# Reading the strips in memory order in the involution's channel reduction

**Profiler page.** One profiled execution on the slowest core, in us unless ns is written; L12 is line 12 of the kernel. 1 busy time (PEld: TensorE's weight loads), 2 busy tenths in 40 slices (PEclk: granted clock), 3 DMA queues, 4 the chain that ended last, 5 costly groups with the idle time before them and its releaser, 6 DMA issues.

```text
span 2765.3 us, 79196 instructions
## 1 busy us (share of the span) xinstructions
PE 2443.3 (88%) x34045; PEld 1948.4 (70%) x34045; DVE 1717.9 (62%) x2320; ACT 1452.6 (53%) x1834; POOL 485.9 (18%) x468
## 2 busy tenths in 40 slices
PE   2198989957997698689999999999899998999998
PEld 1177777745665444368888888888788887787887
DVE  4655555585887634457666766673666763664663
ACT  1033333365776404456666666663566663664663
POOL 2433544402331019610000000001100001000000
PEclk9599999998999999989999999999999999999999
DMA  5011111109000129854554454445333335454211
GB/s 191 27 43 41 49 34 50 42 3 265 14 3 2 47 107 325 311 115 103 116 115 105 105 116 114 102 87 152 69 68 66 61 62 114 56 59 87 30 28 37
DMA packets 173466, 243.46 MB, mean 88 GB/s; under 512 B 46309, under 2 KB 110151, under 8 KB 170503
## 3 DMA queue, kind: packets, MB, share of 16 engines
q1 hardware_dynamic: 160807, 184.70, 29.6%
q0 software_dynamic: 12448, 55.58, 6.3%
HBM read 176.21 MB, written 105.07 MB: 102 GB/s over the span
## 4 chain that ended last, share of the span: by engine, by line
PE 53%; DMA 3%; DVE 1%; ACT 1%; issue 0%; SPq 0%; POOL 0%; DVEq 0%; POOLq 0%
PE psZ L1690 37%; PE psC L1670 13%; PE psZ L1714 3%; DMA area<-ufreq 2%; DVE Y L1811 1%; PE psT L1703 1%; DMA xo<-spill 1%; ACT Y L1767 1%; SPq L1577 0%; SPq L1575 0%; SPq L1574 0%; POOL area L1645 0%; POOL out_x L1641 0%; ACT zT L1784 0%; ACT area L1776 0%
## 5 line engine op out<-in xcount | busy, mean ns | idle before, releaser
L1811 DVE SCALAR_TENSOR_TENSOR Y<-psC,scales,Y 128x1024 f16<-128x1024 f32 x768 | 976.7, 1283 | 458.4 <-ACT Y L1767 458.3
L1690 PE MATMUL psZ<-Y,M 128*128 128x256 f16 x9216 | 1169.8, 275 | 0.0
L1767 ACT ACTIVATE Y<-psC,scales 128x1024 f16<-128x1024 f32 (+2 forms) x864 | 879.5, 1020 | 513.0 <-PE psC L1670 482.3
L1690 PEld LDWEIGHTS psZ<-Y,M 128*128 128x128 f16 x9216 | 867.9, 96 | 148.9
L1670 PE MATMUL psC<-F,area 128*128 128x64 f16 (+2 forms) x6144 | 482.2, 223 | 56.2 <-DMA area<-ufreq 26.6
L1670 PEld LDWEIGHTS psC<-F,area 128*128 128x128 f16 (+1 forms) x6144 | 363.7, 99 | 123.4 <-DVE Y L1811 51.9
L670 ACT ACTIVATE win<-psX 100x1024 f32<-100x1024 f32 x128 | 131.0, 1023 | 216.5 <-PE psX L610 216.5
L781 DVE COPY wide<-psW 100x1024 f32<-100x1024 f32 x128 | 152.2, 1219 | 38.5 <-PE psW L598 36.8
L610 PE MATMUL psX<-weights,strip 128*100 128x128 f32 x1024 | 142.6, 284 | 24.3 <-issue 13.5
L610 PEld LDWEIGHTS psX<-weights,strip 128*100 128x100 f32 x1024 | 114.7, 134 | 37.4 <-issue 22.9
L1632 POOL DMA_DIRECT2D ufreq<-ufreq x42 | 21.0, 499 | 604.4 <-PE psC L1670 604.4
(11 more groups left out here) (222 smaller groups left out, 2404.7 us busy)
## 6 DMA issues: line engine op xcount, KB each, us to landing
area<-ufreq SPq DMA_DIRECT2D x84, 512.0 KB
ufreq<-shared SPq DMA_DIRECT2D x48, 512.0 KB, 5.6
area<-ufreq SPq DMA_DIRECT2D x168, 128.0 KB
ufreq<-ufreq POOLq DMA_DIRECT2D x42, 512.0 KB, 4.2
filt_rows<-filt SPq DMA_DIRECT2D x12, 1152.0 KB
F<-filt_rows SPq DMA_DIRECT2D x48, 288.0 KB
X<-in_x SPq DMA_DIRECT2D x4, 2048.0 KB, 16.5
mats<-mt SPq DMA_DIRECT2D x16, 512.0 KB, 3.3
```

The costliest lines, as they stand in the source:

```text
L1690: last = nc.tensor.matmul(psZ[:, s, 0:COLS], M[:, mh, kq], bass.AP(Y, first, [[8 * YP, P], [across, 2], [XS, 2], [2, XS // 2]]), start=(kq ...
L1767: nc.scalar.activation(dst, src, ACT.Copy, scale=scales[:, 0:1]).then_inc(y_hi, 1)
L1811: nc.vector.scalar_tensor_tensor(out=low, in0=src, scalar=scales[:, 0:1], in1=high, op0=ALU.mult, op1=ALU.subtract).then_inc(y_lo, 1)
```

**Old kernel.**

| what | value |
|---|---|
| time, median of 3 runs | 2764.14 us (2763.86 to 2764.71) |
| the profiled execution: its time, its span | 2767.05 us, 2765.3 us |
| TensorE (PE) matmul busy, share of the span | 2443.3 us, 88% |
| TensorE weight load (PEld) | 1948.4 us, 70% |
| VectorE (DVE) | 1717.9 us, 62% |
| ScalarE (ACT) | 1452.6 us, 53% |
| GpSimd (POOL) | 485.9 us, 18% |
| first and last start of the matmuls of line 587 | 127.8 us, 519.0 us |
| mean granted TensorE clock | 0.954 |

**Reference program.**

```python
def _L0_conv_ref(x, w_reduce, b_reduce, w_span, b_span):
    red = jnp.einsum('bchw,oc->bohw', x, w_reduce) + b_reduce[None, :, None, None]
    ker = jnp.einsum('bohw,ko->bkhw', red, w_span) + b_span[None, :, None, None]
    ker = ker.reshape(B, G, K * K, H, W)
    xp = jnp.pad(x, ((0, 0), (0, 0), (PAD, PAD), (PAD, PAD)))
    patches = jnp.stack([xp[:, :, i * DIL:i * DIL + H, j * DIL:j * DIL + W] for i in range(K) for j in range(K)], axis=2)
    patches = patches.reshape(B, G, Cg, K * K, H, W)
    out = jnp.einsum('bgckhw,bgkhw->bgchw', patches, ker)
    return out.reshape(B, C, H, W)

x = x + _L0_conv_ref(_gn(x), ...)      # B, C, H, W = 4, 128, 64, 64; Cr = 32
```

**Patch.** The read pattern of `reduce` changes its order from (column, block of rows, strip) to (strip, block of rows, column), with the column, one float apart, running fastest. The write pattern is permuted in the same way, so that every sum lands at the place in `psW` where it landed before. Number and size of the matmuls stay.

```diff
@@ -583,8 +583,10 @@
                         for m in range(4):
-                            src = bass.AP(strip, cl % 2 * (8 * GRID * 10) + (m + 3) * 10 + 3, [[16 * GRID * 10, P], [1, 4], [40, 8], [GRID * 10, 8]])
-                            last = nc.tensor.matmul(psW[0:3 * CR, cl % 2, m * 4 * BLKS:(m + 1) * 4 * BLKS], wrT[:], src,
+
+                            src = bass.AP(strip, cl % 2 * (8 * GRID * 10) + (m + 3) * 10 + 3, [[16 * GRID * 10, P], [GRID * 10, 8], [40, 8], [1, 4]])
+                            dst = psW[0:3 * CR, cl % 2, m * 4 * BLKS:(m + 1) * 4 * BLKS].rearrange("p (c r n) -> p n r c", c=4, r=8)
+                            last = nc.tensor.matmul(dst, wrT[:], src,
                                                     start=True, stop=True, skip_group_check=True)
```

**After the run.** Run time went down by 0.69%.

| | before | after |
|---|---|---|
| time, median of 6 runs | 2764.3 us (2761.18 to 2766.61) | 2745.06 us (2741.41 to 2754.87) |
| ratio, 95% interval | | 0.9931 [0.9917, 0.9944] |
| span of the profiled execution | 2765.3 us | 2739.7 us |
| matmuls of `reduce`, busy in all | 61.8 us | 39.2 us |
| one unit's eight records, full clock | 3.85 us | 2.35 us |

The kernel is 19.2 us faster (medians; 15.5 to 22.9 us by the interval), where 24 us were forecast. Line 587 of before is line 589 of after, and later lines move by two.

The account below looks back on a forecast made before the run. TensorE was taken to bound the involution's units, busy 19.89 of 22.10 us. Saving 1.7 us a unit over 16 units gave 27 us, cut to 24 us for short runs: 2740 us from 2764, range 2735 to 2769.

Parts of the forecast that it names:

- TensorE sets the pace, so what the matmuls lose comes off the time.: In the involution, TensorE is busy 19.89 of 22.10 us; the reduce matmuls, 3.85 us per unit, are on the path.
- The unit of about 26 us: In the involution, each of 16 units was taken to last about 26 us, from matmuls at 308.00 and 334.05.
- The excess lies in the reading, not in the writing.: In reduce, 1.89 ns a column against 0.91 contiguous was put on reads jumping 1,440 bytes, with sums written contiguously.
- The doubt the prediction named: Scattered PSUM writes of reduce: costing like scattered reads, 2764 us; 1 ns a column more, 2797 us; chance of slower 0.16.
- It will run like the matmuls over XN, 269 ns of engine time a record.: Each reduce record falls from 483 to 269 ns, losing 214 ns: 1.7 us a unit, 27 us over 16 units.
- for runs of only four floats: A little taken off the 27 us saving in reduce because reads come in short runs, leaving 24 us.

**Why the prediction was right, and what in it was mis-sized.**

**Main cause.** The kernel became faster because the float32 matmuls of the channel reduction now read their moving operand in runs of four neighbouring floats, where before no two floats read one after the other were neighbours (seven steps of eight were 1,440 bytes). A record of 256 columns fell from 635 to 432 ns, the eight records of a unit from 3.85 to 2.35 us. With the read order alone changed and the sums written contiguously as before, the kernel took 0.9934 [0.9908, 0.996] of the time before, as much as the full change (0.9931); with the write order alone changed it took 1.0002 [0.9988, 1.0016].

**"TensorE sets the pace, so what the matmuls lose comes off the time."** Right in the main. The second unit, at full clock, fell from 24.44 to 22.99 us while TensorE's busy time in it fell from 23.40 to 21.95: 1.45 us each. Sixteen units of 1.50 us (3.85 - 2.35) are 24.0 us; the medians show 19.2, and the interval (15.5 to 22.9 us) leaves 24.0 out. (The unit of about 26 us that was read before the forecast was one of the longer ones; seven of the fifteen took 24.4 to 24.6 us. Nothing in the sum hangs on it.)

**Why 19 and not 24.** Two parts of the missing 5 us are in the traces.

- The engine time saved is 22.6 us (61.8 - 39.2), not 24.0. In the first unit the granted clock was 0.50, and there the eight records fell only from 3.91 to 3.70 us (the whole first unit still went from 23.07 to 21.66 us in these two profiles, as its mean granted clock was 0.59 before and 0.64 after; with the new read order and contiguous writes it took 22.63); in the tenth, partly at a lowered clock, they took 2.50 us, not 2.35.
- In the third, seventh and eleventh unit, at full clock in both kernels, the saving was 0.57, 0.82 and 1.12 us (24.44, 24.49 and 24.45 us before; 23.87, 23.67 and 23.33 after), 2.5 us in place of 3 x 1.45: 1.8 us are lost. This recurs and goes with the fast reading: with the new read order and the old, contiguous writes the three units took 23.47, 23.68 and 23.68 us, while with the old read order and the new writes they took 24.63, 24.45 and 24.47. All these units of the two faster kernels hold a gap of 0.2 to 0.5 us before a matmul of `kernels`, and none of the kernel before does. What TensorE waits for in these gaps no trace says.

With both parts taken off, 20.8 us are left, an estimate inside the interval. The two profiles can't be compared more closely. From the first `reduce` to the last the gain was 15.8 us (127.78 to 515.76 us before, 128.10 to 500.29 after), not 15 x 1.50 = 22.5, and 3.9 us of the difference lie in two units, the fifth and the ninth. They took 33.39 and 32.38 us before and 32.88 and 33.75 after, because TensorE stood idle in each for 6.5 to 7.4 us in one piece, again without a wait that the profile shows, and the clock was lowered for a part of each. The ninth unit, before and after:

```profile
334.06:366.44 32.38, 25.18 (x719) 20.65 (x713) 15.35 (x18) 8.86 (x9) 14.75 (x16) 0.89 0.20 58
```

```profile
324.80:358.55 33.75, 24.86 (x719) 21.35 (x713) 15.44 (x18) 9.07 (x9) 14.74 (x16) 0.85 0.22 66
```

The idle pieces are 6.5 us of the 32.38 and 7.4 us of the 33.75. This unit scatters with the reading unchanged too: with the old read order and the new writes it took 34.31 us. Against that, the unchanged code behind the last `reduce` took 8.6 us less in the after profile (2249.5 against 2239.4 us, of which 1.5 are its own `reduce`). Both are of the size by which the changed kernel's six runs differ (2741.41 to 2754.87 us).

**"The excess lies in the reading, not in the writing."** Right, and now shown. The doubt the prediction named, that sums scattered over PSUM in jumps of 256 bytes would cost what scattered reads did or more (2764 or 2797 us), did not come true at any reading speed: 635 ns with contiguous and with spread writes in the old read order, 432 and 432 in the new one, 379 and 379 with contiguous reads (the contiguous writes of the last pair are those of another group of matmuls with as many columns). The medians are over both records of each matmul, so the second record had no price from the spread writing either. The Trainium skill says of this ("PSUM — Partial Sum Buffer", the table of specifications) that any non-contiguous pattern slows matmuls significantly; for these float32 matmuls the measurement says otherwise, and decides.

**"It will run like the matmuls over XN, 269 ns of engine time a record."** This term was mis-sized on both sides. It forecast a loss of 483 - 269 = 214 ns a record; the loss was 177 (483 - 306). The 269 ns were an average over stretches at different clocks: in the kernel before, nine records of the group ran in a stretch (949 to 953 us) of granted clock 0.50 with a mean duration of 646 ns. At full clock the same group, in the kernel after from 940 to 950 us, reads

```profile
L1372 PE MATMUL psA<-XN,mu 128*128 128x256 f32 x12 | 2.9, 388 | 0.0
```

that is 242 ns of engine time and 388 ns for one, close to contiguous. The changed `reduce` in turn was slower than that, 306 ns (432 for one), because its runs begin one float before or after a 16-byte boundary (at floats 33, 43, 53 and 63) and each falls into a piece of one float and a piece of three. With the same runs shifted to multiples of four floats a record takes 379 ns, the contiguous figure. The price fits the number of 16-byte pieces from which only one float is taken: 256 in a record before, 256 ns above contiguous (635 - 379), 1.0 ns each; 64 in a record after, 53 ns above, 0.8 ns each; none with every second float of XN, where each piece gives two, 9 ns above. The number of pieces alone does not fit: it is 128 in a record of the changed kernel and 128 in one over XN, at 53 and 9 ns. Pieces that give two floats or more are almost free. The Trainium skill ("SBUF — State Buffer", the note on cachelines) gives this rule: lines of 16 bytes, at least two hits on a line to hide the access. The trace agrees: 388 ns with two hits on each line, 379 with four, 635 with one.

The discount "for runs of only four floats", 3 us, was thus a guess that hit, by luck: 16 x 1.50 gives the 24 us of the sum, but what it paid for was not short runs but their alignment, and the runs in themselves are free. The forecast of 2740 us was 5 us low in part because every unit was counted at full clock and at the full saving.

**What to carry to other kernels.**

Divide the time of a group of float32 matmuls by its columns and compare with a contiguous one at full granted clock: 1.89 ns a column (61.8 us over 128 records of 256) against 0.91 (89.5 us over 192 records of 512) gave the stride away here. Then order the moving operand so that neighbouring floats, at least two from each 16 bytes, follow each other, put the permutation into the write pattern in PSUM, where it cost nothing in these float32 matmuls, and check where runs begin. In this kernel a strip layout whose inner columns began at a multiple of four floats would save up to another 0.4 us a unit, an estimate from one unit at full clock (22.99 against 22.55 us); no time of the whole kernel shows it.

**What the runs showed of the hardware that was not expected.**

- Spread float32 matmul output in PSUM, 256 bytes from one element to the next, had no price: 379 ns for a record of 256 columns, as with contiguous output.
- The alignment of a run of four floats alone was worth 53 of 432 ns; 64 separate aligned runs read as fast as 256 floats in a row (379 ns both).
- Records at a lowered clock inflate a group's average: 269 ns of engine time over all 96 records of the XN group, 242 at full clock.
- The read order was worth little where the clock was lowered: at granted clock 0.50 eight records took 3.91 us in the old order and 3.70 in the new one, against 3.85 and 2.35 us at full clock. The old reads hardly ran slower at half the clock.
- Faster matmuls opened new idle gaps on TensorE, 0.2 to 0.5 us in three of the units, and these units together saved 1.8 us less than the same number of others would.
